# A two-layer decoder on one core: values formed turned, row normalisation on GpSimd, causal bias in quarters

**Trace summary.** The page is one execution under the profiler, slowest core; times in us unless marked ns, Lnnn a source line. Parts: engine busy times, 40 slices in busy tenths (PEclk is TensorE's granted clock), DMA queues, the critical chain, the costliest instruction groups (busy, mean ns, idle before and its releaser), DMA issues.

```text
span 348.5 us, 11208 instructions
## 1 busy us (share of the span) xinstructions
PE 292.8 (84%) x4189; PEld 227.4 (65%) x4189; DVE 235.1 (67%) x786; ACT 188.0 (54%) x540; POOL 119.3 (34%) x187
## 2 busy tenths in 40 slices
PE   1758999999998979998978789999997569997473
PEld 1223676667766658897968779888896357764242
DVE  4948678987784567465563547655867898665774
ACT  1699855577621236644445346553566695324582
POOL 5501001311133514253766477503552852102000
PEclk9977999999997599999999989999999689999879
DMA  8993000000001010667687866344750110000001
GB/s 262 406 414 137 4 2 12 2 4 6 3 9 34 31 32 17 196 215 233 201 247 249 300 214 176 127 154 145 226 190 24 38 25 18 17 5 0 0 2 30
DMA packets 19765, 38.39 MB, mean 110 GB/s; under 512 B 2152, under 2 KB 13032, under 8 KB 19584
## 3 DMA queue, kind: packets, MB, share of 16 engines
q1 hardware_dynamic: 17504, 34.58, 29.6%
q0 software_dynamic: 1024, 2.10, 2.1%
q10 hardware_dynamic: 1184, 1.00, 0.9%
HBM read 29.87 MB, written 7.73 MB: 108 GB/s over the span
## 4 chain that ended last, share of the span: by engine, by line
PE 57%; issue 8%; ACT 7%; DVE 7%; DMA 1%; POOL 1%; POOLq 0%; SPq 0%; ACTq 0%; DVEq 0%
PE FU L578 14%; PE OA L587 7%; PE OA L787 6%; PE FU L712 4%; PE Sp L726 3%; PE Sp L697 3%; PE OA L816 2%; PE Mp L904 2%; PE Mp L594 1%; PE Qp L894 1%; PE OA L827 1%; PE FU L912 1%; ACT keyT L1122 1%; PE Qp L834 1%; DVE mpad L1348 1%
## 5 line engine op out<-in xcount | busy, mean ns | idle before, releaser
L578 PE MATMUL FU<-xgT,wbuf 128*128 128x128 f32 x480 | 63.7, 283 | 2.5 <-issue 2.0
L578 PEld LDWEIGHTS FU<-xgT,wbuf 128*128 128x128 f32 x480 | 58.5, 195 | 4.2 <-issue 2.8
L470 POOL TENSOR_TENSOR hh<-hh,uu 128x256 f32<-128x256 f32 x60 | 43.6, 735 | 48.3 <-DVE hh L1530 47.3
L464 POOL TENSOR_TENSOR rstd<-powed,minus_half 128x1 f32<-128x1 f32 (+1 forms) x36 | 22.0, 612 | 90.5 <-DVE powed L1183 75.9
L1530 DVE SCALAR_TENSOR_TENSOR hh<-th,FU 128x256 f32<-128x256 f32 x60 | 24.7, 418 | 31.9 <-ACT uu L933 24.8
L943 ACT ACTIVATE th<-FU 128x256 f32<-128x256 f32 x60 | 23.0, 384 | 28.8 <-PE FU L578 23.5
L587 PE MATMUL OA<-wbuf,hh 128*128 128x128 f32 x240 | 32.7, 280 | 0.4 <-POOL hh L470 0.4
L587 PEld LDWEIGHTS OA<-wbuf,hh 128*128 128x128 f32 x240 | 29.6, 194 | 1.0 <-ACT ys L933 0.7
L1053 ACT ACTIVATE pT<-FU 128x1024 f32<-128x1024 f32 x16 | 16.4, 1022 | 16.1 <-PE FU L712 16.1
L933 ACT ACTIVATE uu<-FU 128x256 f32<-128x256 f32 x60 | 22.9, 382 | 0.0
L492 POOL DMA_INDIRECT xg<-xall,slot x16 | 16.0, 1002 | 16.1 <-DVE slot L1456 12.6
(11 more groups left out here) (277 smaller groups left out, 701.5 us busy)
## 6 DMA issues: line engine op xcount, KB each, us to landing
wbuf<-in_w SPq DMA_DIRECT2D x30, 768.0 KB
xg<-zeros SPq DMA_DIRECT2D x2, 2048.0 KB, 15.5
xg<-xg SPq DMA_DIRECT2D x30, 64.0 KB
yg<-ys SPq DMA_DIRECT2D x30, 64.0 KB, 3.0
params<-in_params SPq DMA_DIRECT2D x1, 1501.5 KB, 10.2
x<-in_x ACTq DMA_DIRECT2D x1, 512.0 KB, 4.7
text<-in_ctx SPq DMA_DIRECT2D x1, 512.0 KB, 7.1
out<-x SPq DMA_DIRECT2D x4, 128.0 KB, 1.8
```

Of the source, the lines that this page charges most:

```text
L464: return nc.gpsimd.tensor_tensor(o, base, exponent[:, 0:o.shape[1]], ALU.pow)
L470: nc.gpsimd.tensor_tensor(hh[:, u % NB, :], hh[:, u % NB, :], uu[:, u % NB, :], ALU.mult)\
L578: ins = mm(FU[:, v % 2, 256 * part + P * i:256 * part + P * i + P], wbuf[:, u % WB, c:c + P], xgT[:, u % 2, :], start=True, stop=True)
```

**Starting point.**

| what | before |
|---|---|
| median of 3 runs | 357.11 us |
| the profiled execution, its own time | 350.3 us |
| its span in the profile | 348.5 us |
| mean granted TensorE clock | 0.936 |
| TensorE busy | 292.8 us (84%), 4189 products |
| VectorE busy | 235.1 us (67%), 786 instructions |
| ScalarE busy | 188.0 us (54%), 540 instructions |
| GpSimd busy | 119.3 us (34%), 187 instructions |
| chain that ended last | TensorE 57%, issue 8%, ScalarE 7%, VectorE 7% |

**Reference program.**

```python
x = x + L0_attn(layernorm(x))            # "A": quantised weights and rows, rope, causal softmax
x = x + L0_xattn(layernorm(x), ctx)      # "B": softmax over ctx with a padding mask
x = x + L0_moe(layernorm(x))             # 8 experts, top 2 of 8, 128 -> 512 -> 128
x = x + L1_attn(layernorm(x))            # "D": causal scores, no softmax, see below
x = x + L1_match(l2norm(layernorm(x)), l2norm(ctx))   # row of ctx that fits best
x = x + L1_ffn(layernorm(x))             # 128 -> 512 -> 128, piecewise-linear gelu

# B, per head:  y = softmax(q k^T * SCALE + mask) v,             out = y Wo + bo
# D, per head:  y = tril(q k^T) v * exp(-(x Wn^T + bn)),         out = y Wo + bo
```

**Change tried.** The stages are these.

- For B and D, the value rows become the stationary operand and p the moving one, so the output stands turned (128 channels x 64 queries for each of the tile's two sequences, in the two banks of OA). Each head's eight columns stand in a block of 32 whose other columns are zero, and the four heads of a block of 32 partitions add up. B's sums come from a second set of 32 products with `every`, which holds ones in place of the values.
- The turn of y on TensorE and its copy on ScalarE are left for A alone. VectorE writes the turned rows directly, for B with a reciprocal over 128 columns in place of 16.
- D's decay weights are repeated for the eight columns of a head, projected turned, and their bias goes into the exponential.
- Layer normalisation of the rows of B, D, the experts and the last layer goes from VectorE to GpSimd.
- The causal bias of A is written by four products of 64 rows in place of two of 128.
- The five tables of ORDER are new. The number of fillers is 97 before and 99 after.

```diff
+            def normalise(o, t):
+                return nc.gpsimd.tensor_scalar(o, x[:, t, :], mv[:, t, 0:1], rstd[:, t:t + 1], ALU.subtract, ALU.mult)
+
+            def front(n):
+                pool.wait_ge(S["rstd_ready"], n + 1)
+                if n >= DEEP:
+                    pool.wait_ge(S["xT_mm"], n - DEEP + 1)
+                normalise(xn[:, n % DEEP, :], tile[n]).then_inc(S["xn_centred"], 1)
...
+            def last_norm(p):
+                pool.wait_ge(Z["rstd_ready"], p + 1)
+                pool.wait_ge(G["xT_mm"], p + 1)
+                normalise(xz[:, 0, :], 2 * p)
+                normalise(xz[:, 1, :], 2 * p + 1).then_inc(Z["xn_ready"], 1)
...
             def project_values(n):
-                fill("Mp", (S["added"], nth(n, "D") + 1))
+                fill("Mp", (S["n_in"], nth(n, "D") + 1))
                 pe.wait_ge(S["xT_in"], n + 1)
                 mm(Mp[:, 0:D], xnT[:, n % DEEP, :], w_v["D"][:, 0:D], start=True, stop=True)
-                for a in range(2):
-                    for r in range(2):
-                        ins = mm(Mp[64 * r:64 * r + 64, D + 8 * a:D + 8 * a + 8], xnT[:, n % DEEP, 64 * a:64 * a + 64],
-                                 w_v["D"][:, D + 8 * r:D + 8 * r + 8], start=True, stop=True)
-                ins.then_inc(S["projv_mm"], 1)
+                mm(Mp[:, D:2 * D], w_v["D"][:, D:2 * D], xnT[:, n % DEEP, :], start=True, stop=True).then_inc(S["projv_mm"], 1)
...
             def masked_out(bank, table):
-                for c in range(2):
-                    mm(bank[:, c, :], identb[:, :], table[:, :].unsqueeze(1).to_broadcast([P, 8, 64]), start=True, stop=False,
-                       skip_group_check=True)
+                for a in range(2):
+                    for r in range(2):
+                        rows = slice(64 * r, 64 * r + 64)
+                        mm(bank[64 * a:64 * a + 64, r, :], identb[rows, rows], table[rows, :].unsqueeze(1).to_broadcast([64, 8, 64]),
+                           start=True, stop=False, skip_group_check=True)
...
+            def values_turned(n):
+
+                b = n % DEEP
+                src = textv[:, tile[n] if kind[n] == "B" else b, :, :]
+                for name in ("Op", "AC"):
+                    fill(name, (S["normed"], n + 1))
...
+                for sums in range(2 if kind[n] == "B" else 1):
+                    for j in range(4):
+                        for g in range(4):
+                            for a in range(2):
+                                rows = slice(64 * a, 64 * a + 64)
+                                left = every[rows, j, :] if sums else src[rows, g, 32 * j:32 * j + 32]
+                                ins = mm(OA[32 * g:32 * g + 32, a, 64 * sums:64 * sums + 64], left, pT[rows, b, 4 * g + j, :],
+                                         start=j == 0, stop=j == 3)
+                ins.then_inc(S["pv_mm"], 1)
...
             def project_out(n):
                 b = n % DEEP
                 bank, name = out_bank(n)
                 fill(name, (S["x_updated"], n + 1))
-                pe.wait_ge(S["yT_in"], n + 1)
+                if kind[n] == "A":
+                    pe.wait_ge(S["yT_in"], nth(n, "A") + 1)
+                else:
+                    pe.wait_ge(S["normed"], n + 1)
...
-                nc.scalar.activation(nexp[:, i % 4, :], nn[:, n % DEEP, :], ACT.Exp, scale=-1.0).then_inc(S["n_in"], 1)
+                act.wait_ge(Z["b1_ready"], 1)
+                nc.scalar.activation(nexp[:, i % 4, :], Mp[:, D:2 * D], ACT.Exp, bias=decay_b[:, 0:1], scale=-1.0).then_inc(S["n_in"], 1)
...
+                turned = yT[:, b, :].rearrange("p (a q) -> p a q", a=2)
+                rest = rden[:, :].rearrange("p (a q) -> p a q", a=2)
...
                 if L == "D":
                     j = nth(n, "D")
                     dve.wait_ge(S["n_in"], j + 1)
-                    v.tensor_tensor(out, o, nexp[:, j % 4, :].rearrange("p (a h) -> p a h", a=2).unsqueeze(3).to_broadcast([P, 2, 8, HD]),
-                                    ALU.mult).then_inc(S["normed"], 1)
+                    v.tensor_tensor(turned, OA[:, :, 0:64], nexp[:, j % 4, :].rearrange("p (a q) -> p a q", a=2), ALU.mult)\
+                        .then_inc(S["normed"], 1)
                     return
...
+                if L == "B":
+                    link(v.reciprocal(rest, OA[:, :, 64:128]))
+                    v.tensor_tensor(turned, OA[:, :, 0:64], rest, ALU.mult).then_inc(S["normed"], 1)
+                    return
```

More of the change, by code:

```diff
@@ L78 @@
[L78 to L91, removed]
@@ L97 @@
-    "scalar": """
[L98 to L116, removed]
@@ new lines @@
+        rotC:10 rotB:10 norm:7 rotA:11 shift:9 norm:8 rotC:11 update:6 rotB:11 qadd:9 pstats:0 shift:10 update:7 qadd:10
+        update:8 pstats:1 lgcopy:0 route:0 shift:11 slots:0 shift:12 qadd:11 norm:9 qadd:12 lgcopy:1 route:1 ymax:9 slots:1
+        norm:10 ymax:10 yq:9 norm:11 yq:10 update:9 stats:13 norm:12 ymax:11 yq:11 update:10 stats:14 shift:13 update:11
+        stats:15 qadd:13 table:0 spread:0 gate:0 norm:13 gate:1 gate:2 shift:14 gate:3 gate:4 qadd:14 gate:5 shift:15
+        update:12 qadd:15 update:13 pstats:2 mults:0 gate:6 gate:7 gate:8 gate:9 norm:14 gate:10 gate:11 lgcopy:2 route:2
@@ new lines @@
+        slots:2 norm:15 gate:12 update:14 gate:13 update:15 pstats:3 gate:14 gate:15 gate:16 gate:17 gate:18 lgcopy:3 gate:19
+        route:3 gate:20 gate:21 slots:3 table:1 gate:22 gate:23 gate:24 gate:25 gate:26 gate:27 gate:28 gate:29 spread:1
+        gate:30 gate:31 gate:32 gate:33 gate:34 gate:35 comb:0 stats:16 gate:36 gate:37 gate:38 comb:1 gate:39 comb:2 stats:17
+        add:16 shift:16 norm:16 gate:40 gate:41 comb:3 stats:18 stats:19 add:17 mults:1 shift:17 gate:42 gate:43 update:16
@@ new lines @@
+        gadd:2 update:23 gstats:3 gnorm:3 nodes0:2 nodes1:2 best:3 gadd:3 blend0:2 blend1:2 nodes0:3 nodes1:3 blend0:3
+        blend1:3 finish:2 finish:3""",
+    "scalar": """
+        textin:0 xq:0 textin:1 xq:1 xTin:0 xTin:1 textin:2 xq:2 textin:3 xq:3 xTin:2 qkvout:0 tkin:0 rms:0 xTin:3 tkin:1
+        qkvout:1 xq:4 qkvout:2 take:0 xTin:4 rms:1 rms:2 tkin:2 take:1 qkvout:3 tkin:3 take:2 rms:3 exps:0 take:3 qkvout:4
+        exps:1 yw:0 exps:2 yTin:0 yw:1 tnin:0 rms:4 yTin:1 mscale:0 exps:3 take:4 yw:2 xTin:5 xTin:6 yTin:2 take:5 yw:3 yTin:3
+        tnin:1 xTin:7 take:6 exps:4 take:7 xTin:8 xq:9 xq:10 xTin:9 qkvout:9 xTin:10 take:8 exps:5 qkvout:10 exps:6 yw:4
+        yTin:4 rms:9 exps:7 tnin:2 xq:11 take:9 tnin:3 rms:10 xTin:11 exps:8 qkvout:11 take:10 xTin:12 rms:11 take:11 exps:9
+        pTin:0 take:12 pTin:1 exps:10 exps:11 exps:12 yw:9 yTin:9 yw:10 yTin:10 xTin:13 take:13 yw:11 yTin:11 xgTin:0 xTin:14
+        exps:13 take:14 xTin:15 xgTin:1 uo:0 uo:1 xgTin:2 uo:2 xgTin:3 uo:3 take:15 uo:4 ysave:0 uo:5 zexp:0 ysave:1 exps:14
+        xgTin:4 uo:6 uo:7 uo:8 ysave:2 xgTin:5 pTin:2 uo:9 uo:10 uo:11 xgTin:6 ysave:3 ysave:4 exps:15 ysave:5 uo:12 xgTin:7
+        uo:13 uo:14 xgTin:8 uo:15 ysave:6 xgTin:9 uo:16 uo:17 pTin:3 ysave:7 xgTin:10 uo:18 uo:19 ysave:8 uo:20 uo:21 ysave:9
+        xgTin:11 xgTin:12 uo:22 uo:23 xgTin:13 uo:24 uo:25 ysave:10 uo:26 ysave:11 xgTin:14 uo:27 ysave:12 uo:28 uo:29
+        ysave:13 xgTin:15 ysave:14 uo:30 uo:31 xgTin:16 uo:32 uo:33 xgTin:17 uo:34 xgTin:18 ysave:15 uo:35 uo:36 xgTin:19
+        uo:37 xTin:16 ysave:16 take:16 uo:38 uo:39 ysave:17 xgTin:20 xgTin:21 nexp:16 zexp:1 ysave:18 xTin:17 uo:40 uo:41
+        xgTin:22 take:17 ysave:19 nexp:17 xTin:18 uo:42 xTin:19 uo:43 take:18 ysave:20 uo:44 nexp:18 nexp:19 uo:45 take:19
+        xgTin:23 ysave:21 ysave:22 uo:46 uo:47 xgTin:24 xgTin:25 uo:48 uo:49 xgTin:26 uo:50 ysave:23 xgTin:27 gTin:0 uo:51
+        uo:52 ysave:24 uo:53 pickin:0 ysave:25 xgTin:28 uo:54 uo:55 xgTin:29 ysave:26 zTin:0 uo:56 uo:57 ha0:0 uo:58 ha1:0
+        ysave:27 gTin:1 uo:59 ysave:28 ysave:29 pickin:1 gelu0:0 gelu1:0 zTin:1 hq0:0 ha0:1 ha1:1 xTin:20 gelu0:1 hq1:0
+        xTin:21 gelu1:1 take:20 nexp:20 take:21 nexp:21 hq0:1 xTin:22 xTin:23 take:22 hq1:1 nexp:22 take:23 nexp:23 gTin:2
+        pickin:2 zTin:2 ha0:2 ha1:2 gTin:3 gelu0:2 pickin:3 gelu1:2 zTin:3 hq0:2 ha0:3 ha1:3 gelu0:3 hq1:2 gelu1:3 hq0:3 hq1:3""",
@@ new lines @@
+    "tensor": """
+        fillMp text:0 fillFU0 fillAC text:1 fillFU1 fillFU1 xT:0 fillSp xT:1 fillAC text:2 fillFU0 text:3 fillOp fillQp xT:2
+        proj:0 tk:0 xT:3 tk:1 tk:2 proj:1 turn:0 proj:2 xT:4 scores:0 proj:3 turn:1 tk:3 turn:2 maxT:0 scores:1 tv:0 again:0
+        scores:2 turn:3 maxT:1 values:0 proj:4 again:1 scores:3 maxT:2 values:1 swap:0 again:2 maxT:3 fillQp yT:0 swap:1
+        values:2 out:0 tnT:0 again:3 tv:1 yT:1 fillSp tv:2 fillOp turn:4 out:1 tv:3 values:3 swap:2 scores:4 xT:5 yT:2 fillFU1
+        xT:6 proj:5 swap:3 out:2 maxT:4 scores:5 yT:3 tnT:1 out:3 proj:6 xT:7 again:4 maxT:5 proj:7 scores:6 xT:8 again:5 xT:9
+        proj:8 proj:9 scores:7 xT:10 values:4 maxT:6 scores:8 proj:10 again:6 maxT:7 values:5 swap:4 again:7 maxT:8 yT:4
```

(150 more changed lines are left out.)

136 lines of the change are left out of this document (43 added, 93 removed).

**After the run.** New time over old: 1.0646, so slower.

| | before | after |
|---|---|---|
| median | 353.16 us (10 runs) | 376.4 us (10 runs) |
| ratio, 95% interval | | 1.0646 [1.0563, 1.073] |
| the profiled execution, its own time | 350.3 us | 380.05 us |
| its span | 348.5 us | 377.1 us |
| mean granted TensorE clock | 0.936 | 0.905 |

The change makes the kernel slower by 6.5%. The times of before are those taken beside the changed kernel. The profiled execution of after lies 3.65 us above its median, so small differences of its stages mean little; what follows leans on the experiments. Of the 28.6 us between the two spans, 16.3 us have arisen before the first product of the experts, where the jobs of A and B run, 7.8 us in the stretch of the experts, and 4.5 us behind it.

What follows compares the result with a forecast made beforehand. TensorE was taken to set the time where the change acts first, waiting chains in the tail; somewhat over half of about 14 us saved TensorE work, about 9 us, gave 357.1 - 9 = 348 us, between 339 and 357.

Steps and rivals of the forecast that it cites:

- The sum on TensorE: TensorE's work in the turn of y, causal bias and values: about -14 us, somewhat over half counted as gain.
- the turn of y: On TensorE, turning the rows of y for layers B and D goes away altogether: 7.1 us.
- the causal bias: Layer A on TensorE: four products on separate quadrants take an estimated half of the time, -5 us for both tables.
- the values: Products of B and D on TensorE at 22 ns each: 11.3 us for 9.9, 5.6 for 9.1, together -2 us.
- The reciprocal: VectorE in B's jobs: 128 columns for 16, estimated 1.0 us, eight times; about even against the turn and its copy.
- The way to the slower side: B's jobs: TensorE waits with both output banks held, 8 x 1.3 us; with GpSimd's tail 366 us; slower: chance 0.07.
- GpSimd's normalisation: 16 of 24 rows at 449 ns, plus experts and last layer, leave VectorE: -7 us at least; tail gives a little back.
- The stretch: From 60 to 100 us TensorE, busy 38.36 of 40 us, sets the time; work removed is worth up to its length.

**Why the prediction was wrong.**

It forecast 348 us, faster, and the kernel takes 376.4 us for 353.16, 6.5% slower.

**The main cause.** B's sums of weights, which before came nearly free as a ninth column beside each head's values, are 32 products a job of their own after the change. A kernel that has just the turned values of B and D took 374.92 us, as slow as the whole change; taking only the products for the sums out of it gave back 17.5 of 23 us (374.92 to 357.46 us). By the traces about half of that, 8.6 us, is the time of these products. The other half, 7.9 us, are stops in the middle of groups of products that wait for nothing; they lie at every 256th instruction of TensorE, where a new packet of its program begins. That they are waits for instructions is read from this place, and no run tested it. The split is an estimate, as TensorE's clock differed between the two profiles.

The clock itself is not the main cause. TensorE worked 39 us at the lower level before, 46 us with the turned values alone (at 421 for 275 ns some 2.5 us of the 23), and 57 us in the much faster kernel without the sums.

**The sum on TensorE was mis-sized.** The forecast took 14 us of work off TensorE: -7 for the turn of y, -5 for the causal bias, -2 for the values. The three measured -7.1, -3.1 and +4.4 us, together -5.8. TensorE's whole busy time went from 292.8 to 298.0 us; the rest of that is spread over other groups, and 18 us more of all its work ran at the lower of the clock's two levels (a product of the experts takes 421 ns there for 275 ns), worth about 6 us by an estimate. The term that was mis-sized most is that of the values. It was worked out as 64 and 32 products a job at 22 ns, where the 22 ns came from 512 records of 256 products: a product in f32 leaves two records. Counted alike, 8 x 128 and 8 x 64 records at 22 ns come to 34 us for 19.0, which by the forecast's own way makes the whole sum about +3 us in place of -14. Measured were 15 ns a record and 23.4 us.

**Small products were priced by their busy time alone.** This is the step that nothing in the forecast covered: even the 5.8 us that these three terms did save turned into a loss of 23 us, as TensorE's idle time grew from 56 to 79 us. A job of B now has 256 instructions in its values, and without a stop they take 1.5 to 1.6 us, while a packet of 256 needs 2.1 to 3.0 us from its start to TensorE's next instruction at the long stops. It fits that TensorE runs dry where such a group meets the equally dense scores: 9.3 us of stops with the turned values alone, 6.6 us in the whole change, 0.7 us before. The trace of before already held the sign, in two stops of 0.4 and 0.3 us at the same edge.

**The reciprocal.** B's reciprocal over 128 columns was estimated at 1.0 us and took 0.96 us, and it was called about even against the turn of y and its copy, which left the same chain. It seems not to be even: with the turned values and a reciprocal of 16 columns the kernel took 368.42 us for 374.92, about the 5.6 us by which the eight got shorter, though the intervals overlap; and without the sums, but with the long reciprocal, it was still 1.7% above the kernel before. The way to the slower side that was named, 366 us by the held banks and the long reciprocal, fits this smaller part of the loss, some 6 us, and not the larger one.

**GpSimd's normalisation.** VectorE was to gain 0.449 us for each tile. The true price on VectorE was 0.34 us (the mean held one instruction of 2.4 us), and GpSimd takes 0.8 to 0.9 us. Done alone it costs 6 us (ratio 1.0229), and TensorE's waits for the normalised rows of the last layer grew by 4.6 us. In the changed kernel putting it back on VectorE gave 2 us, no more than the runs scatter; its places there made 10.3 us of waits of their own, so what GpSimd costs beside the rest stays open. VectorE's busy time fell by 7 us (235.1 to 228.3), and the kernel got slower all the same.

**The stretch was read rightly.** TensorE was busy for 38.36 of the 40 us from 60 to 100 us before the change, so it had next to no room to hide a stop or an added product, and 16.3 of the 28.6 us between the two spans arose ahead of the experts. The new tables are not the cause: the whole change in the old order of stages took 375.85 us.

**What to carry to other kernels.**

Before products are split into smaller ones, count instructions as well as columns: each f32 product left two loads and two products in TensorE's queue here, and dense runs of small ones met stops at the edges of the packets that bring the program. A sum that rides along as one more column of each head is nearly free (before, B's products with it took 9.9 us, and D's as many without it 9.1 us); as products of its own it cost 17.5 us here. Check how many records one product leaves when a pace is taken from a row, and take the median, not the mean, of a group with few members.

**What the runs showed of the hardware that was not expected.**

- TensorE's program arrives, by the counts above, in packets of 16,384 bytes, 256 instructions, about 1.1 us each. Over the eight kernels profiled, 24 stops of more than 0.6 us stand ahead of an instruction without a wait, and 23 of them at the edge of a packet, 193 modulo 256 in this program; TensorE went on 2.1 to 3.0 us after the packet had started.
- The closest two packets of a kernel started 3.5 to 4.0 us apart, whichever kernel. That is 64 to 73 instructions in a microsecond; the values of a job of B run at 160 or more (256 in 1.5 to 1.6 us).
- A second kind of stop, about 0.4 us every 0.75 us, two to five in a row, shows on TensorE during GpSimd's indirect DMAs and up to 0.8 us behind them, before the change (106.3 to 107.8 us; the DMA instruction ran from 106.04 to 107.00 us) and after (110.0 to 111.5 us). The one stop of more than 0.6 us that is not at the edge of a packet, 1.1 us in the kernel with the normalisation put back, ends such a row. No run was made on its cause.
